# Another order of samples in one of two streams, a shorter opening and new turn tables in an eight-layer kernel

**Profile.** The page is one execution under the profiler, slowest core; times in us unless marked ns, Lnnn a source line. Parts: engine busy times, 40 slices in busy tenths (PEclk is TensorE's granted clock), DMA queues, the critical chain, the costliest instruction groups (busy, mean ns, idle before and its releaser), DMA issues.

```text
span 1406.5 us, 15058 instructions
## 1 busy us (share of the span) xinstructions
PE 1093.9 (78%) x4959; PEld 691.4 (49%) x4959; DVE 889.0 (63%) x1919; ACT 633.1 (45%) x1196; POOL 281.9 (20%) x258
## 2 busy tenths in 40 slices
PE   0988756766988879778678685789999899896881
PEld 0534612233754534343347452475545556796781
DVE  4588679997747686767835689922744652453542
ACT  1543366432663238645327982264262433632330
POOL 1200112334121001222040136202000023005204
PEclk9999967875998989978889897999999889899996
DMA  9000000003420000000034430171000014548882
GB/s 375 9 0 1 1 0 0 0 1 110 140 81 10 0 0 0 1 1 0 9 127 145 137 94 25 50 236 56 1 1 0 1 45 155 182 161 270 267 304 65
DMA packets 49332, 107.61 MB, mean 77 GB/s; under 512 B 4824, under 2 KB 32352, under 8 KB 48608
## 3 DMA queue, kind: packets, MB, share of 16 engines
q1 hardware_dynamic: 44576, 93.32, 20.3%
q0 software_dynamic: 4096, 8.40, 1.9%
q10 hardware_dynamic: 576, 4.87, 0.8%
HBM read 91.81 MB, written 14.75 MB: 76 GB/s over the span
## 4 chain that ended last, share of the span: by engine, by line
PE 42%; DVE 22%; ACT 13%; issue 9%; DMA 7%; POOL 6%; SPq 1%; DVEq 0%; POOLq 0%; ACTq 0%
PE ps L1913 6%; PE ps L1632 5%; DMA expert_ring<-in_e_dram 4%; PE ps L1851 4%; PE ps L1745 4%; DVE up L1335 3%; PE ps L1580 3%; PE ps L1822 2%; POOL slots_dram L715 2%; PE ps L1902 2%; PE ps L1685 2%; DVE big L1342 2%; POOL up L725 1%; ACT big L953 1%; PE ps L1951 1%
## 5 line engine op out<-in xcount | busy, mean ns | idle before, releaser
L1851 PE MATMUL ps<-big,expert_ring 128*128 128x128 f32 x1160 | 155.1, 283 | 31.3 <-DMA expert_ring<-in_e_dram 19.2
L658 POOL TENSOR_TENSOR rstd<-ve,nhalf 128x4 f32<-128x4 f32 (+1 forms) x41 | 47.3, 1154 | 593.7 <-DVE ve L1115 480.8
L1335 DVE TENSOR_TENSOR_SCAN up<-cv,big 128x512 f32<-128x512 f32 x128 | 152.7, 1231 | 20.9 <-ACT cv L904 16.8
L1851 PEld LDWEIGHTS ps<-big,expert_ring 128*128 128x128 f32 x1160 | 143.0, 196 | 46.1 <-DMA expert_ring<-in_e_dram 25.3
L1745 PE MATMUL ps<-big,consts 128*128 128x512 f32 x256 | 152.9, 728 | 2.4 <-DVE big L1342 2.4
L695 POOL TENSOR_TENSOR big<-big,mt 128x512 f32<-128x512 f32 x64 | 85.9, 1346 | 281.0 <-ACT mt L897 159.0
L1913 PE MATMUL ps<-big,weights 128*128 128x512 f32 x256 | 114.3, 594 | 0.8 <-DVE big L1505 0.8
L1762 PE MATMUL ps<-q,row_pick 96*128 96x512 bf16 x128 | 54.3, 448 | 75.9 <-DVE big L1342 60.7
L1822 PE MATMUL ps<-expert_ring,big 128*128 128x128 f32 x792 | 106.6, 278 | 5.8 <-ACT big L953 3.6
L1822 PEld LDWEIGHTS ps<-expert_ring,big 128*128 128x128 f32 x792 | 97.9, 193 | 15.0 <-ACT big L953 9.0
L1453 DVE SCALAR_TENSOR_TENSOR big<-ps,expert_ring,key 128x128 f32<-128x128 f32 x184 | 51.8, 344 | 81.0 <-PE ps L1851 58.0
(11 more groups left out here) (247 smaller groups left out, 1935.3 us busy)
## 6 DMA issues: line engine op xcount, KB each, us to landing
expert_ring<-in_e_dram SPq DMA_DIRECT2D x46, 836.0 KB, 4.9
expert_ring<-in_e_dram SPq DMA_DIRECT2D x53, 578.0 KB, 4.4
big<-slots_dram SPq DMA_DIRECT2D x21, 256.0 KB, 3.7
results_dram<-mt SPq DMA_DIRECT2D x21, 256.0 KB, 5.1
weights<-in_w_dram ACTq DMA_DIRECT2D x1, 3072.0 KB, 18.6
slots_dram<-big SPq DMA_DIRECT2D x2, 1024.0 KB, 18.5
weights<-in_w_dram SPq DMA_DIRECT2D x1, 1600.0 KB, 11.0
big<-in_sel_dram SPq DMA_DIRECT2D x1, 1024.0 KB, 5.1
```

Source lines behind the costliest of these rows:

```text
L1335: dve.tensor_tensor_scan(UP[s][:, j, PAD:PAD + T], CV[s][:, j, :], BIG2[s][:, j, :], 0.0, ALU.mult, ALU.add).then_inc(m_scan[s], 1)
L1851: last = pe.matmul(bank4(s, r if m else b % 2)[:, k, :], ring[:, q % RING, r * T + k * P:r * T + (k + 1) * P], XGT[s][:, b // 4 % 4, b % 4 ...
```

**Starting point.**

- median of 3 runs (lowest to highest): 1407.08 us (1404.48 to 1407.4)
- profiled execution: time, span: 1408.27 us, 1406.5 us
- TensorE busy: 1093.9 us (78%), 4959 matmuls
- VectorE busy: 889.0 us (63%)
- ScalarE busy: 633.1 us (45%)
- GpSimd busy: 281.9 us (20%)
- mean granted TensorE clock: 0.894
- chain that ended last, by engine: PE 42%, DVE 22%, ACT 13%, issue 9%, DMA 7%, POOL 6%

**Task.**

```python
def _layernorm(x, axis=-1, eps=1e-05):
    m = jnp.mean(x, axis=axis, keepdims=True)
    v = jnp.var(x, axis=axis, keepdims=True)
    return (x - m) / jnp.sqrt(v + eps)
...
    x = x + _L0_attn_ref(_layernorm(x, axis=-1), ...)  # 0 "first block": projection, 4-tap conv, state-space scan, gate, norm, projection
    x = x + _L0_ffn_ref(_layernorm(x, axis=-1), ...)   # 1 feed-forward with token shift
    x = x + _L1_attn_ref(_layernorm(x, axis=-1), ...)  # 2 Mamba: 256 channels x 16 states
    x = x + _L1_ffn_ref(_layernorm(x, axis=-1), ...)   # 3 mixture of 8 experts, top 2, gelu
    x = x + _L2_attn_ref(_layernorm(x, axis=-1), ...)  # 4 linear attention
    x = x + _L2_ffn_ref(_layernorm(x, axis=-1), ...)   # 5 ternary feed-forward
    x = x + _L3_attn_ref(_layernorm(x, axis=-1), ...)  # 6 last state-space scan
    x = x + _L3_ffn_ref(_layernorm(x, axis=-1), ...)   # 7 mixture of 8 experts, top 2, gated silu
```

```python
            dA = jnp.exp(jnp.einsum('bld,dn->bldn', dt, A))
            dBu = jnp.einsum('bld,bln->bldn', dt * u, Bm)

            def step(hc, inp):
                dA_t, dBu_t, C_t = inp
                hc = dA_t * hc + dBu_t
                y_t = jnp.einsum('bdn,bn->bd', hc, C_t)
                return (hc, y_t)
```

**Patch.** It has three parts. (1) Stream 1 takes layer 0 of both its rounds first, then layers 1 and 2 of round 0, layers 1 and 2 of round 1, and the rest as before. (2) The opening: the constants are cut differently and loaded in another order, the samples of round 0 are asked for ahead of the tables and weights; the `ready` barrier goes; VectorE's late tables (`late_setup`) follow the queries of the first sample inside the walk, ScalarE's decay tables (`decay_tables`) follow the branch, and its weight loads (`later_weights`) follow the first BT copy; the wait for the first weights moves to the matmul that reads them; the selectors are staged in the expert ring and not in a tile of stream 1. (3) All five turn tables of `RUNS` are new. The diff, with the tables cut to one line each:

```diff
@@ -72,8 +72,8 @@
     _n += _w
 PTOT = _n
 
-CCOLS = [("ident", P), ("tri", T), ("iota8", NE), ("blocks", NBLK + 1), ("limits", PAIR * NC), ("pos", T), ("m_ref", REF + 64), ("mod128", T),
-         ("mod64", T), ("pick", 32)]
+CCOLS = [("ident", P), ("tri", T), ("iota8", NE), ("blocks", NBLK + 1), ("limits", PAIR * NC), ("pick", 32),
+         ("pos", T), ("m_ref", REF + 64), ("mod128", P), ("mod64", P)]
 
 COFF = {}
 _n = 0
@@ -108,7 +108,7 @@
 
 FRONT, BACK = (0, 1, 2), (4, 5, 6)
 PLAYS = [[(k, r) for r in range(ROUNDS) for k in (*FRONT, 3, *BACK)] + [(7, 0)],
-         [(k, r) for r in range(ROUNDS) for k in FRONT] + [(3, 0)] + [(k, r) for r in range(ROUNDS) for k in BACK] + [(7, 0)]]
+         [(0, 0), (0, 1)] + [(k, r) for r in range(ROUNDS) for k in FRONT[1:]] + [(3, 0)] + [(k, r) for r in range(ROUNDS) for k in BACK] + [(7, 0)]]
 
 
 def members(m, i):
@@ -138,44 +138,42 @@
 
 RUNS = {
     "pe": [
-        1, 1, 1, 1, 1, 1, 8, 1, 4, 5, 2, 2, 2, 2, 1, 1, 1, 1, 2, 2, 1, 2, 2, 2, 2, 5, 3, 2, 2, 5, 27, 1, 3,
...
     "act": [
-        1, 1, 1, 1, 1, 1, 8, 1, 1, 3, 2, 2, 1, 1, 2, 1, 4, 1, 3, 2, 1, 3, 1, 1, 1, 3, 3, 3, 2, 3, 3, 1, 2,
...
     "dve": [
-        1, 1, 1, 1, 1, 1, 1, 1, 7, 2, 1, 3, 4, 1, 1, 1, 1, 1, 1, 3, 1, 4, 2, 1, 3, 2, 1, 4, 4, 1, 1, 2, 1,
...
     "pool": [
-        1, 1, 1, 1, 1, 1, 1, 1, 1, 1, 2, 2, 4, 1, 2, 1, 2, 1, 2, 1, 2, 1, 2, 1, 2, 2, 1, 2, 8, 8, 9, 4, 1,
...
     "sp": [
-        1, 1, 23, 35, 57, 2, 1, 8, 1, 5, 1, 22],
...
 }
 NLAYERS = 8
 
@@ -254,13 +252,14 @@
         Q64 = [CV[s][0:N0, 1, :] for s in range(NB)]
         XH = [CV[s][:, 0, :].rearrange("p (c n) -> p c n", c=NC) for s in range(NB)]
         XH2 = [CV[s][:, 1, :].rearrange("p (c n) -> p c n", c=NC) for s in range(NB)]
-        SETUP = BIG1[0][:, :, :].rearrange("p k n -> p (k n)")
+        SETUP = MT[0]
         SPL = [q[:, 0:T // 2].bitcast(BF16) for q in QSPL]
         SM = sb("row_pick", [96, 32], BF16)
         ekey = sb("ekey", [N0, REF + 64])
         eq128 = sb("eq128", [N0, P])
         eq64 = sb("eq64", [N0, P])
         rden = sb("rden", [P, T])
+        STAGE = ring[:, :, :].rearrange("p k n -> p (k n)")[:, 0:2 * NB0 * P]
         nega = sb("nega", [P, 2 * NM])
         omu = sb("omu", [P, 2])
         nhalf = sb("nhalf", [P, PAIR * NC])
@@ -314,13 +313,12 @@
         oneb = sb("one_bf16", [P, 1], BF16)
 
 
-        in_sem = {n: sem(f"in_{n}") for n in ("p", "c", "selr", "sel", "r8", "a")}
+        in_sem = {n: sem(f"in_{n}") for n in ("p", "c", "pos", "tables", "selr", "sel", "r8", "a")}
         wsem = [sem(f"in_w{i}") for i in range(4)]
         setup_dve = sem("setup_dve")
         setup_act = sem("setup_act")
         setup_pe = sem("setup_pe")
         known = sem("known")
-        ready = sem("setup_ready")
         go = {e: sem(f"go_{e}") for e in ("pe", "act", "dve", "pool")}
         general_ended = sem("general_ended")
         stored = sem("stored")
@@ -525,8 +523,8 @@
 
         def cn(name, rows=P):
             o, width = COFF[name]
-            kept = COFF["pos"][0]
-            return CN[0:rows, o:o + width] if o < kept else SETUP[0:rows, o - kept:o - kept + width]
+            kept, staged = COFF["pos"][0], COFF["m_ref"][0]
+            return CN[0:rows, o:o + width] if o < kept else SETUP[0:rows, o - staged:o - staged + width]
 
         def bank(s, k):
             return PS[:, 4 * (s % NS) + k, :]
@@ -588,22 +586,24 @@
         def _(sp):
             sp.dma_start(BIG1[1][:, 0, :], a_d).then_inc(in_sem["a"], 16)
             sp.dma_start(PR[:], p_d).then_inc(in_sem["p"], 16)
-            sp.dma_start(BIG1[1][:, 4:8, :], sel_d[:, 0:2 * NB0 * P].rearrange("p (k n) -> p k n", k=4))\
-                .then_inc(in_sem["selr"], 16)
-            kept = COFF["pos"][0]
+            kept, staged = COFF["pos"][0], COFF["m_ref"][0]
             sp.dma_start(CN[:], c_d[:, 0:kept]).then_inc(in_sem["c"], 16)
-            sp.dma_start(SETUP[:, 0:CTOT - kept], c_d[:, kept:CTOT]).then_inc(in_sem["c"], 16)
+            for i in STREAMS:
+                sp.dma_start(X[i][:], x_d[i]).then_inc(x_in[i], 16)
+            sp.dma_start(SETUP[0:N0, 0:CTOT - staged], c_d[0:N0, staged:CTOT]).then_inc(in_sem["tables"], 16)
             sp.dma_start(W[:, cuts[0]:cuts[1]], w_d[:, cuts[0]:cuts[1]]).then_inc(wsem[0], 16)
+            sp.wait_ge(wsem[0], 16)
+            sp.dma_start(rden[:], c_d[:, kept:staged]).then_inc(in_sem["pos"], 16)
             sp.dma_start(R8[:], r8_d).then_inc(in_sem["r8"], 16)
-            for i in range(NB):
-                sp.dma_start(X[i][:], x_d[i]).then_inc(x_in[i], 16)
-
+            sp.dma_start(STAGE, sel_d[:, 0:2 * NB0 * P]).then_inc(in_sem["selr"], 16)
             sp.wait_ge(setup_pool, 1)
             for k in STREAMS:
                 flat = xs_d[k].rearrange("(p b) n -> p (b n)", p=P)
                 for lo, hi in ((0, 4 * T), (4 * T, NBLK * P)):
                     sp.dma_start(flat[:, lo:hi], BIG2[1][:, :, :].rearrange("p k n -> p (k n)")[:, 0:hi - lo])\
                         .then_inc(zeroed, 16)
+            for i in range(NS, NB):
+                sp.dma_start(X[i][:], x_d[i]).then_inc(x_in[i], 16)
 
             loads = expert_loads()
 
@@ -733,7 +733,6 @@
                 yield from power(s, s_var, s_rs)
 
             pool.memset(BIG2[1][:, :, :], 0.0).then_inc(setup_pool, 1)
-            pool.wait_ge(ready, 2)
             pool.wait_ge(known, 3)
             alike = pool.value_load(flag[0:1, 0:1], min_val=0, max_val=1)
 
@@ -755,21 +754,22 @@
 
             def setup():
                 act.wait_ge(in_sem["p"], 16)
-                act.wait_ge(in_sem["c"], 32)
 
                 act.activation(sc[0:N0, 0:1], pr("a0")[0:N0], ACT.Exp).then_inc(setup_act, 1)
                 act.activation(nega[:, :], pr("alog", 0, 32), ACT.Exp).then_inc(setup_act, 1)
                 act.activation(sc[:, 2:3], pr("alpha"), ACT.Exp).then_inc(setup_act, 1)
                 act.activation(sc[:, 3:4], pr("beta"), ACT.Exp).then_inc(setup_act, 1)
                 act.wait_ge(setup_act, 4)
+                act.activation(sc[:, 4:6], sc[:, 2:4], ACT.Ln, bias=1.0).then_inc(setup_act, 1)
+
+            def decay_tables():
                 act.wait_ge(setup_dve, 2)
+                act.wait_ge(in_sem["tables"], 16)
                 act.activation(ekey[:, :], cn("m_ref", N0), ACT.Exp, scale=sc[0:N0, 16:17])
-                act.activation(eq128[:, :], cn("mod128", N0)[:, 0:P], ACT.Exp, scale=sc[0:N0, 1:2])
-                act.activation(eq64[:, :], cn("mod64", N0)[:, 0:P], ACT.Exp, scale=sc[0:N0, 1:2])
-                act.activation(sc[:, 4:6], sc[:, 2:4], ACT.Ln, bias=1.0).then_inc(setup_act, 1)
-                act.wait_ge(setup_act, 5)
-                act.drain().then_inc(ready, 1)
-
+                act.activation(eq128[:, :], cn("mod128", N0), ACT.Exp, scale=sc[0:N0, 1:2])
+                act.activation(eq64[:, :], cn("mod64", N0), ACT.Exp, scale=sc[0:N0, 1:2])
+
+            def later_weights():
                 act.wait_ge(wsem[0], 16)
                 for i in (1, 2, 3):
                     act.dma_start(W[:, cuts[i]:cuts[i + 1]], w_d[:, cuts[i]:cuts[i + 1]]).then_inc(wsem[i], 16)
@@ -834,6 +834,8 @@
                     yield
                     act.wait_ge(l0_bc[s], l0_bc.at(s, 0))
                     act.activation(BT[s][:, :], bank(s, 0)[0:N0, :], ACT.Copy).then_inc(l0_bt[s], 1)
+                    if s == 0 and not general:
+                        later_weights()
                     for k in range(8):
                         c, h = k // 2, k % 2
                         yield
@@ -1033,6 +1035,7 @@
 
             with act.If(alike == 0):
                 first_block_general(act, "act", state_space(True), own)
+            decay_tables()
             walk("act", dict(enumerate([state_space(False), feed_forward, mamba, experts(0), attention, ternary,
                                         last_scan, experts(1)])))
 
@@ -1084,28 +1087,27 @@
                 dve.drain()
                 dve.tensor_scalar(sc[0:N0, 1:2], sc[0:N0, 16:17], -1.0, None, ALU.mult)\
                     .then_inc(setup_dve, 1)
+                dve.drain()
+
+            def late_setup():
+                yield
                 dve.tensor_scalar(omu[:, 0:2], pr("mu_r", 0, 2), -1.0, 1.0, ALU.mult, ALU.add)
-                dve.tensor_scalar(nega[:, :], nega[:, :], -1.0, None, ALU.mult).then_inc(setup_dve, 1)
-
+                dve.tensor_scalar(nega[:, :], nega[:, :], -1.0, None, ALU.mult)
                 dve.wait_ge(setup_act, 5)
-                dve.tensor_scalar(sc[:, 6:8], sc[:, 4:6], EPS6, None, ALU.add).then_inc(setup_dve, 1)
-                dve.wait_ge(setup_dve, 4)
-                dve.tensor_tensor(sc[:, 8:9], sc[:, 6:7], sc[:, 7:8], ALU.mult).then_inc(setup_dve, 1)
-                dve.wait_ge(setup_dve, 5)
-                dve.tensor_scalar(sc[:, 9:10], sc[:, 8:9], 8.0 ** 0.5, None, ALU.mult).then_inc(setup_dve, 1)
-                dve.wait_ge(setup_dve, 6)
```

(38 more changed lines are left out.)

**Outcome.** Change in run time: +0.71%.

| | before | changed |
|---|---|---|
| median of 20 runs each | 1409.49 us | 1419.87 us |
| lowest to highest | 1404.48 to 1417.37 us | 1412.28 to 1428.38 us |
| ratio, 95% interval | | 1.0071, 1.0051 to 1.0091 |
| span of the profiled execution | 1406.5 us | 1418.7 us |
| TensorE busy, mean granted clock | 1093.9 us, 0.894 | 1101.9 us, 0.89 |

The account below looks back on a forecast made before the run. Where the change acts, TensorE, the busiest engine, was not taken as the limit: VectorE reaches 93.95 per 100 us as both streams meet in Mamba. 1407 - 8 (opening) - 12 (order) = 1387 us, range 1367 to 1404.

Parts of the forecast that it names:

- 1407 - 8 - 12: Whole kernel: 1407 us before, less 8 us net from the opening and 12 us from stream 1's new order, giving 1387 us.
- strongest way to the other side: New tables make streams block each other at new meetings: two badly filled stretches cost 30 us, about 1429 us; slower 0.14.
- the new order was to bring 12 us: Mamba, 136 to 336 us: stream 1's dense second first block fills TensorE better; a third of the bound, counted as 12 us.
- 8 us net: Opening: about 9 us of tables and perhaps 2 us of constants gained, 3 us charged for moved VectorE work.
- the tables behind the flag: Opening, 14.14 to 24.03 us: about 9 of these 9.9 us go by branching once the flag is known.
- the shorter load of constants: Opening, ahead of the tables: a shorter load gives perhaps 2 us more.
- the issue at the branch: Opening, behind the tables: 6.33 us of issue at the branch and the first sample's statistics; the issue stays.
- 3 us to the late tables: Behind the first block's queries: some 6 us of VectorE work moves where it is busy 74.26 of 100; 3 us charged.
- the Mambas meet less: From 136 to 336 us: stream 1 runs dense TensorE work while stream 0 is in Mamba, so their Mambas overlap less.
- a third of a 33 us bound: 136 to 336 us filled like 436 to 536 us: 134 us of TensorE takes about 167 instead of 200; 12 us counted.
- TensorE's wait for VectorE's products with C: Mamba, 36 to 640 us: TensorE waits 39.6 us for VectorE's products, a sign that TensorE is not the limit there.

**Why the forecast of 1387 us was wrong.**

**The main cause.** The change was slower because its new turn tables are worse behind the end of sample 1's attention, a part of the program that neither the new order nor the new opening touches. With the old turns put back there, and all else of the change kept, the kernel took 1392.94 us instead of 1419.87 (ratios to the kernel before 0.9879 and 1.0071). The new turns put there into the kernel before made it 1437.39 us (ratio 1.019). Of the 27 us, 19 to 22 lie between the ends of sample 1's and sample 3's attention (with the old turns only behind that stretch it took 1411.57 us, ratio 1.0038).

**The step that failed** was the sum "1407 - 8 - 12": it had no term for the new tables outside the first layers. The forecast named them only as its strongest way to the other side and gave slower a chance of 0.14. The guess there was two more stretches in which TensorE is filled badly, for 30 us. The kind was right, but nothing in the sum weighed it. That the 27 us measured are near it is in part luck: 5 to 8 of them lie behind the badly filled stretch. A second term was mis-sized: the new order was to bring 12 us, and with the new turns of the first layers it brought 3.7.

**What the new turns do.** Attention goes through eight steps in which TensorE, ScalarE and VectorE wait for each other; the ternary layer is nearly all matmuls, and can fill those waits. These are 20 us windows of most of the ternary layer's matmuls, those from its second stage on (TensorE busy, weight loads busy, clock, DMA share, GB/s), first with the old turns behind sample 1's attention, then in the changed kernel:

```profile
946.00:966.00 20.00, 19.66 (x46) 8.37 (x44) 1.00 0.13 36
966.00:986.00 20.00, 5.64 (x12) 2.20 (x12) 1.00 0.00 0
986.00:1006.00 20.00, 2.90 (x6) 1.14 (x6) 1.00 0.01 1
1006.00:1026.00 20.00, 5.81 (x14) 2.56 (x15) 1.00 0.00 0
1026.00:1046.00 20.00, 11.27 (x24) 4.09 (x22) 0.91 0.00 1
1046.00:1066.00 20.00, 12.51 (x28) 5.16 (x28) 1.00 0.00 1
```

```profile
946.00:966.00 20.00, 20.00 (x48) 8.93 (x47) 1.00 0.09 26
966.00:986.00 20.00, 4.24 (x10) 1.52 (x8) 0.85 0.00 1
986.00:1006.00 20.00, 0.00 (x0) 0.00 (x0) 0.98 0.00 1
1006.00:1026.00 20.00, 0.00 (x0) 0.00 (x0) 0.83 0.00 1
1026.00:1046.00 20.00, 0.00 (x0) 0.00 (x0) 0.88 0.00 0
1046.00:1066.00 20.00, 10.36 (x25) 4.81 (x26) 0.95 0.00 0
1066.00:1086.00 20.00, 17.27 (x41) 7.35 (x39) 1.00 0.00 1
```

The changed kernel has none of these matmuls from 986 to 1046 us, where sample 2's attention runs beside sample 1's last scan, another chain of short steps; then it runs sample 2's ternary layer nearly alone. All engines in the changed kernel's windows (busy us of TensorE, weight loads, VectorE, ScalarE, GpSimd, then as above):

```profile
966.00:986.00 20.00, 15.81 (x61) 8.91 (x60) 7.35 (x21) 6.20 (x9) 1.01 (x1) 0.85 0.00 1
986.00:1006.00 20.00, 15.01 (x53) 8.31 (x52) 14.55 (x23) 13.56 (x31) 0.00 (x0) 0.98 0.00 1
...
1026.00:1046.00 20.00, 15.04 (x49) 8.86 (x48) 18.04 (x38) 4.59 (x9) 1.05 (x2) 0.88 0.00 0
1046.00:1066.00 20.00, 20.00 (x47) 8.85 (x46) 4.84 (x6) 7.79 (x10) 0.00 (x0) 0.95 0.00 0
1066.00:1086.00 20.00, 20.00 (x62) 10.06 (x61) 1.92 (x2) 4.12 (x6) 0.00 (x0) 1.00 0.00 1
```

TensorE is idle for 4 to 5 us in each of the first three rows, and in the last two it is full while VectorE does 4.84 and 1.92 us. With the old turns it is idle for at most 2.4 us in any of the windows from 946 to 1086 us. Over the whole stretch between the ends of the two attentions that is 26.7 us idle instead of 15.2 us with the old turns, and a clock of 0.92 instead of 0.97, so that what is left runs slower too. TensorE's largest waits there (for what, us in total, times, longest), first with the old turns, then in the changed kernel:

```profile
PE ps L1597 <- DVE key L1550: 3.5, 1, 3.5
PE ps L1893 <- DVE up L1499: 3.3, 6, 1.3
PE ps L1580 <- DVE cv L1136: 2.9, 3, 1.5
```

```profile
PE ps L1575 <- DVE cv L1131: 7.8, 4, 3.2
PE ps L1592 <- DVE key L1545: 6.4, 2, 4.6
PE ps L1888 <- DVE up L1494: 3.2, 3, 1.6
PE ps L1888 <- DVE cv L1484: 1.4, 2, 0.7
PE ps L1888 <- ACT cv L973: 1.3, 1, 1.3
```

The waits of attention's matmuls (L1893, now L1888) grow from 3.7 to 6.2 us in all; more is lost where nothing fills the wait for the layer norm that opens a layer (L1136, now L1131: 4.9 us more) and for VectorE's keys of the last scan (L1550, now L1545: 2.9 us more).

The clock has two levels, 1.2 and 2.4 GHz, and a row's value is their mean. Two windows of 10 us in the changed kernel:

```profile
976.00:986.00 10.00, 6.15 (x13) 2.62 (x12) 6.27 (x20) 4.33 (x6) 1.01 (x1) 0.69 0.01 2
...
1006.00:1016.00 10.00, 10.00 (x40) 7.47 (x40) 5.79 (x9) 1.63 (x3) 0.00 (x0) 0.66 0.00 0
```

In the first TensorE was busy for 6.15 of 10 us; ahead of the second, from 996 to 1006 us, for 5.32. The Trainium skill's page "TensorE: Matmul & The Clock Gate", Part 1, says that the array's default is the throttled level and that activity releases it; these rows agree, being lowest in or right behind windows in which TensorE has idled. One row with the old turns doesn't: 0.91 from 1026 to 1046 us, with TensorE busy throughout.

The Trainium skill's page "Perfetto Trace Analysis", Optimization Strategy, says that interleaving stretches with different busiest engines may help; the exchange of turns agrees, with 1392.94 us for the kernel whose rows interleave them and 1419.87 for the one whose rows don't. That the blocks cause the loss rests on these rows and on the exchange of whole stretches of turns; moving the ternary matmuls alone was not tried. Two kernels with old turns on one part of the stretch, and behind it, took 1407.13 and 1411.43 us (ratios 0.9976 and 1.0008), so most of the loss stays with either part on new turns. Each has a block of one stream's steps at the join, with a cost of its own, so how the loss divides stays open.

**The opening was right in kind and sized too small.** The forecast said 8 us net; alone, with the old order and old tables, it brought 11 (1396.63 us, ratio 0.9895, 0.9853 to 0.9937, whose upper end is 9 us). The first statistics start 15.3 us earlier: 8.9 us are the tables behind the flag (from 13.62 to 24.03 us before, from 9.68 to 11.16 us now; 9 forecast), 3.4 us the shorter load of constants (TensorE's first work at 10.11 before, at 6.75 now; 2 forecast), and 2.4 us the issue at the branch, 6.33 before and 3.92 now, which I had said would stay. About 3 us of it are gone by the end of sample 0's first block, which ends 12 us earlier. The forecast charged 3 us to the late tables, but that they cost it isn't shown. VectorE is done with them at 33.75 us and then waits 1.95 us for TensorE (start us, us, engine, line, idle before):

```profile
35.70 2.18 DVE L1167 TENSOR_TENSOR mt<-ps,consts 128x512 f32<-128x512 f32 x4 [1.95 <-PE ps L1597]
```

**The order moved the meeting of the Mambas and was worth little.** The forecast was that the Mambas meet less and that a third of a 33 us bound would be kept (counted as 12 us; a third is 11). The scans from 236 to 336 us fell from 40 to 22, and the kernel with the new order and front turns has TensorE at work for 15 us more between 136 and 336 us than the one with the new opening alone. But the forecast looked no further. Between the same two kernels the scans from 336 to 436 us are 28 instead of 8, and TensorE works 75.28 instead of 85.81 us; over the 400 us from 136 to 536 us its gain is 4.7 us (301.4 against 296.6). TensorE's wait for VectorE's products with C, on which the forecast leaned, is 39.2 us in the changed kernel and was 39.6. Order and front turns together brought 3.7 us (1396.63 to 1392.94), not told from nothing. Stream 1 came out of its experts 18 us earlier, and sample 1's attention then took 15 us longer; stream 0, whose order is unchanged, was no faster (872 against 874 us at sample 2's Mamba). What the order and the front turns are worth each was not separated.

**What to carry to other kernels.**

A change that regenerates a static schedule is a change everywhere; compare the milestones (when each layer of each sample ends) of every layer, also of those whose work is untouched, before crediting or blaming the part that was meant. Where two orders pass through the same point on every engine, schedules can be cut and exchanged there, which gives the value of each stretch; where two pieces meet at no such point, the steps that join them have a cost of their own. A change that relieves a stretch may move its load to the next one: sum over both before counting the gain. And a stream that runs ahead on the dense layers can take away the filler that the other stream's chains need, as the windows here read: look for windows in which one engine is full and the others empty, next to windows in which none is full.

**What the runs showed of the hardware.**

- The issue time between the branch on a loaded flag and VectorE's first work was 6.33 us in the kernel before, and 3.92, 3.39 and 3.25 us in three kernels with the new opening, by their chains of waits. The Trainium skill's page "Runtime: NRT & Kernel Launch", Instruction fetch mechanics, says that a taken branch whose target lies outside the window of instructions at hand waits for a DMA fetch of them; no run here separates such a fetch from the rest of the issue time. The three large weight loads were issued ahead of the branch before and behind it now; that they make the difference was not tried.
- Each of the ternary layer's float32 matmuls of 512 columns stands in the trace as two records (256 for the 128 matmuls of L1913), each 592 ns long; in a run of them the next record starts 0.43 us behind the last. Attention's float32r matmuls of the same shape stand as one record each (192 of L1883), 397 ns long, with starts 0.24 us apart where nothing holds them up. All this is at a clock of 1.00. Counted by the starts, a float32 matmul keeps TensorE for 0.86 us and a float32r one for 0.24 us, so a matmul's kind counts in how much of a wait it fills.
- One program on one core spread from 1403.53 to 1418.26 us over the runs of the kernel before, at mean clocks from 0.884 to 0.904; the four runs with all old turns behind sample 1's attention lay within 2.4 us, at 0.888 to 0.891. Differences of 4 us, as between the kernels with and without the new order and front turns, are below what a few runs of each can tell.
